# Layer norm of a vision tower: reciprocal rows in 64-wide tiles, merged copies and two products per group

## The chip, the cores and the metric

The kernel runs on one core of one Trainium2 chip. The metric is the time of one execution on the device in microseconds (us), the median of several runs. A core has TensorE (matrix products into PSUM, eight banks of 512 float32 columns on 128 partitions), VectorE, ScalarE, GpSimd and SyncE (which here only issues transfers). The engines run their own programs in order and meet at semaphores.

## The reference

A vision tower of 128 images. Each image becomes 64 patch tokens and a class token of width 128, and then passes two attentions and two feed-forward parts, each behind a layer norm and with a residual:

```python
h = _L0_tok_ref(x, ...)
h = h + _L0_attn_ref(_layernorm(h), ...)
h = h + _L0_ffn_ref(_layernorm(h), ...)      # 64 experts, top 2
h = h + _L1_attn_ref(_layernorm(h), ...)
h = h + _L1_ffn_ref(_layernorm(h), ...)      # 8 experts, top 2

def _layernorm(x, axis=-1, eps=1e-05):
    m = jnp.mean(x, axis=axis, keepdims=True)
    v = jnp.var(x, axis=axis, keepdims=True)
    return (x - m) / jnp.sqrt(v + eps)
```

There are 128 x 65 = 8320 tokens, and everything is float32 in this part.

## The kernel before, in words

The hidden state `h` lies in SBUF with the 128 features on the partitions and the 8320 tokens along the columns, and so does the normalised copy `xn`. The program is a row of stages, each in a block of its own which all engines leave before the next begins: the patch embedding, a small fold of weights (`fold_first`), `layer_norm` "a0", attention, `layer_norm` "f0", the routed feed-forward part, a second fold, `layer_norm` "a1", attention, `layer_norm` "f1" and the dense mixture of eight experts. `layer_norm` thus runs four times; the stage f0 also has transfers of later weights on SyncE's queue (L221), which its block waits for.

`layer_norm` takes ten groups of 832 tokens. A group g passes these steps. The features lie on the partitions, so sums over features are matrix products.

- `center` (TensorE, L229): two matmuls of 416 columns with `center_w` (identity minus 1/128) give the tokens minus their mean, in PSUM. They rotate over three banks, so each waits until ScalarE has copied the half group three halves earlier.
- copy (ScalarE, L273): two copies of 416 columns into `xc`, which has four buffers, each of a group. A copy of group g waits until VectorE has finished the product of group g-4.
- `deviation` of group g-1 (ScalarE, L265) stands next in ScalarE's order, then the square of group g (L281), which reads `xc`.
- `variance` (TensorE, L236): four matmuls of 208 columns with 32 columns of weights put the variance of each quarter of the group, repeated on 32 rows, on its own 32 partitions of bank 3. So a square root and a reciprocal of 208 columns serve 832 tokens.
- `inverse` (VectorE, L291): the reciprocal of the deviation, 208 columns.
- `spread` (TensorE, L245): four matmuls, each with 32 rows of weights and of `rstd`, spread the reciprocals over 128 partitions, into banks 4 to 7. It waits until the product of the group before has read them.
- `normalise` (VectorE, L296): one product of 832 columns, `xc` times the spread reciprocals, into `xn`.

Each engine's order is written out in its loop. TensorE: center(g), variance(g-1), spread(g-2). ScalarE: the copies of g, deviation(g-1), the square of g. VectorE: inverse(g), normalise(g-1). `since(engine, semaphore, value)` is a wait that is left out while the value is not positive.

In the trace a float32 matmul shows as two records (and two weight loads), so a group has four records of L229, eight of L236 and eight of L245.

Of the kernel before, what the change touches and what calls it, by code (L numbers as in the profile page):

```python
# [11 lines left out]
FP32 = mybir.dt.float32  # L12
U32 = mybir.dt.uint32
BF16 = mybir.dt.bfloat16
ALU = mybir.AluOpType
ACT = mybir.ActivationFunctionType
AX = mybir.AxisListType

P = 128
D = 128  # L20
# [157 lines left out]
            pipelined(dve, chunks, 2, 0, 2, step)  # L178


def layer_norm(nc, tag, tokens, h, xn, ps, center_w, mean_w, spread_w, loads=()):

    n = 208
    Q = 4  # L190
    QP = P // Q
    half = 2 * n
    groups = tokens // (Q * n)
    assert groups * Q * n == tokens
    SX = 4
    ctx, sb, sem = stage_scope(nc)
    with ctx:  # L197
        xc = sb(f"centered_{tag}", [P, SX, Q, n])
        sq = sb(f"squared_{tag}", [P, 2, Q, n])
        sd = sb(f"deviation_{tag}", [P, 2, n])  # L200
        rstd = sb(f"rstd_{tag}", [P, 2, n])
        eps = sb(f"eps_{tag}", [P, 1])
        warm = sb(f"warm_{tag}", [P, 1])
        eps_set, warmed = sem(f"eps_set_{tag}"), sem(f"warmed_{tag}")
        center_ps, copied = sem(f"center_ps_{tag}"), sem(f"copied_{tag}_s")
        squared, var_ps = sem(f"squared_{tag}_s"), sem(f"var_ps_{tag}")
        sd_done, rstd_done = sem(f"sd_done_{tag}"), sem(f"rstd_done_{tag}")
        spread_ps, normed = sem(f"spread_ps_{tag}"), sem(f"normed_{tag}")
        block = ctx.enter_context(nc.Block())

        def since(eng, sm, value):
            if value > 0:
                eng.wait_ge(sm, value)

        if loads:
            loaded = sem(f"weights_in_{tag}")

            @block.sync
            def _(sp):
                for dst, src in loads:  # L220
                    sp.dma_start(dst, src).then_inc(loaded, 16)  # L221
                sp.wait_ge(loaded, 16 * len(loads))

        @block.tensor
        def _(pe):
            def center(g):
                for q in (2 * g, 2 * g + 1):
                    since(pe, copied, q - 2)
                    nc.tensor.matmul(ps[:, q % 3, 0:half], center_w[:, :], h[:, q * half:(q + 1) * half],  # L229
                                     start=True, stop=True).then_inc(center_ps, 1)  # L230

            def variance(g):
                pe.wait_ge(squared, g + 1)
                since(pe, sd_done, g)
                for i in range(Q):
                    last = nc.tensor.matmul(ps[i * QP:(i + 1) * QP, 3, 0:n], mean_w[:, 0:QP],  # L236
                                            sq[:, g % 2, i, :], start=True, stop=True)
                last.then_inc(var_ps, 1)

            def spread(g):  # L240
                pe.wait_ge(rstd_done, g + 1)
                since(pe, normed, g)
                for i in range(Q):
                    rows = slice(i * QP, (i + 1) * QP)
                    last = nc.tensor.matmul(ps[:, 4 + i, 0:n], spread_w[rows, :], rstd[rows, g % 2, :],  # L245
                                            start=True, stop=True)
                last.then_inc(spread_ps, 1)

            for g in range(groups + 2):
                if g < groups:  # L250
                    center(g)
                if 1 <= g <= groups:
                    variance(g - 1)
                if g >= 2:
                    spread(g - 2)

        @block.scalar
        def _(act):
            act.wait_ge(eps_set, 1)
            nc.scalar.activation(warm[:, :], eps[:, :], ACT.Sqrt).then_inc(warmed, 1)  # L260

            def deviation(g):
                act.wait_ge(var_ps, g + 1)
                since(act, rstd_done, g - 1)
                nc.scalar.activation(sd[:, g % 2, :], ps[:, 3, 0:n], ACT.Sqrt, bias=eps[:, 0:1])\  # L265
                    .then_inc(sd_done, 1)

            for g in range(groups + 1):
                if g < groups:
                    since(act, normed, g - SX + 1)  # L270
                    for q in (2 * g, 2 * g + 1):
                        act.wait_ge(center_ps, q + 1)
                        nc.scalar.activation(xc[:, g % SX, 2 * (q % 2):2 * (q % 2) + 2, :],  # L273
                                             ps[:, q % 3, 0:half].rearrange("p (i n) -> p i n", n=n),
                                             ACT.Copy).then_inc(copied, 1)
                if g >= 1:
                    deviation(g - 1)
                if g < groups:
                    act.wait_ge(copied, 2 * g + 2)
                    since(act, var_ps, g - 1)  # L280
                    nc.scalar.activation(sq[:, g % 2], xc[:, g % SX], ACT.Square).then_inc(squared, 1)  # L281
            act.wait_ge(warmed, 1)

        @block.vector
        def _(dve):
            nc.vector.memset(eps[:, :], EPS).then_inc(eps_set, 1)

            def inverse(g):
                dve.wait_ge(sd_done, g + 1)
                since(dve, spread_ps, g - 1)  # L290
                nc.vector.reciprocal(rstd[:, g % 2, :], sd[:, g % 2, :]).then_inc(rstd_done, 1)  # L291

            def normalise(g):
                dve.wait_ge(copied, 2 * g + 2)
                dve.wait_ge(spread_ps, g + 1)
                nc.vector.tensor_tensor(xn[:, g * Q * n:(g + 1) * Q * n].rearrange("p (i n) -> p i n", n=n),  # L296
                                        xc[:, g % SX], ps[:, 4:4 + Q, 0:n], ALU.mult).then_inc(normed, 1)

            for g in range(groups + 1):
                if g < groups:  # L300
                    inverse(g)
                if g >= 1:
                    normalise(g - 1)
# [1163 lines left out]


def fold_first(nc, ps, mean_w, ident, w_v, alpha_col_raw, alphas, bv_col, w_out, b_out, b_out_all, b_q, neg_b_q,
               w_cls, dist_pair, spread_w, center_w):  # L1470

# [2 lines left out]
    ctx, sb, sem = stage_scope(nc)  # L1476
    with ctx:
# [4 lines left out]
        folded_ps, folded = sem("folded_ps"), sem("folded")  # L1482
# [24 lines left out]
        @block.vector  # L1507
        def _(dve):
            nc.vector.memset(mean_w[:, :], 1.0 / D).then_inc(folded, 1)
            nc.vector.memset(spread_w[:, :], 1.0 / 32).then_inc(folded, 1)  # L1510
            nc.vector.memset(dist_pair[:, :, :], 0.0).then_inc(folded, 1)
            nc.vector.tensor_scalar(neg_b_q[:, :], b_q, -1.0, None, ALU.mult).then_inc(folded, 1)
            dve.wait_ge(folded, 1)
# [9 lines left out]
            nc.vector.tensor_tensor(b_out_all[:, :], ps[:, 1, 0:1], b_out, ALU.add).then_inc(folded, 1)  # L1523
            dve.wait_ge(wcls_ps, 1)
            nc.vector.tensor_copy(w_cls[:, :], ps[:, 3, 0:D]).then_inc(folded, 1)
            dve.wait_ge(folded, 7)


def fold_second(nc, ps, ident, w_v, w_out, w_cls, wt_t, w_out2, w_dist):
# [34 lines left out]
def vit_tower(nc, A, images, out):  # L1564

    tokens = images * SEQ
    spent.clear()
    ctx = ExitStack()
    with ctx:
        ps = ctx.enter_context(nc.psum_tensor("ps", [P, 8, BANK], FP32))  # L1570
# [13 lines left out]
        xn = ctx.enter_context(nc.sbuf_tensor("xn", [P, tokens], FP32))  # L1584
        mean_w = ctx.enter_context(nc.sbuf_tensor("mean_w", [P, P], FP32))
        center_w = ctx.enter_context(nc.sbuf_tensor("center_w", [P, P], FP32))
        spread_w = ctx.enter_context(nc.sbuf_tensor("spread_w", [P, P], FP32))
        alphas_raw = ctx.enter_context(nc.sbuf_tensor("alphas_raw", [SEQ, ORDER, H], FP32))
        alphas = ctx.enter_context(nc.sbuf_tensor("alphas", [P, CH, ORDER], FP32))
        w_cls = ctx.enter_context(nc.sbuf_tensor("w_cls", [P, D], FP32))  # L1590
# [13 lines left out]
        with ExitStack() as patch_scope:  # L1604
            own_loads = []
            for name in ("w_tok", "b_tok", "pos", "cls"):
# [4 lines left out]
                        S["pos"], S["cls"], own_loads, first_loads)  # L1611
        fold_first(nc, ps, mean_w, S["ident"], S["a0_wqkv"][:, 2 * INNER:3 * INNER], S["a0_alpha_col"][:, :, :],
                   alphas, S["a0_bv"][:, :], S["a0_wout"], S["a0_bout"][:, :], b_out0, S["a0_bqk"][:, 0:CH],
                   neg_b_q, w_cls, dist_pair, spread_w, center_w)
        layer_norm(nc, "a0", tokens, h, xn, ps, center_w, mean_w, spread_w)
        attention(nc, "a0", images, h, xn, ps, S["ident"], S["a0_wqkv"], S["a0_wout"], S["a0_wout_sw"], b_out0,
                  neg_b_q[:, :], S["a0_bqk"][:, CH:2 * CH], w_cls, alphas, None, None, None, mean_w)
        rest = place([n for n in A if n.startswith(("f0_", "a1_", "f1_"))]
# [1 line left out]
        rest += swapped("a1_wout")  # L1620
        rest += [(dist_pair[i * PATCHES:(i + 1) * PATCHES, i, :], A["dist"][0][1:SEQ]) for i in range(2)]
        w_dist = ctx.enter_context(nc.sbuf_tensor("w_dist", [P, D], FP32))
        layer_norm(nc, "f0", tokens, h, xn, ps, center_w, mean_w, spread_w, rest)
        routed_mlp(nc, tokens, h, xn, ps, S["f0_router"], S["expert_ids"], S["before"], S["all_ones"], S["ident"],
                   S["f0_w1"], S["f0_b1"], S["f0_w2"], S["f0_b2"])
        fold_second(nc, ps, S["ident"], S["a1_wqkv"][:, 2 * INNER:3 * INNER], S["a1_wout"], w_cls,
                    S["a1_wt_t"], S["a1_wout2"], w_dist)
        layer_norm(nc, "a1", tokens, h, xn, ps, center_w, mean_w, spread_w)
        attention(nc, "a1", images, h, xn, ps, S["ident"], S["a1_wqkv"], S["a1_wout"], S["a1_wout_sw"],
                  S["a1_bout"], None, None, w_cls, None, w_dist, S["dist"], dist_pair, mean_w)  # L1630
        layer_norm(nc, "f1", tokens, h, xn, ps, center_w, mean_w, spread_w)
        dense_mixture(nc, tokens, h, xn, ps, S["ident"], S["f1_gate"], S["f1_gate_b"], S["expert_ids"],
                      S["f1_w1"], S["f1_b1"], S["f1_w2"], S["f1_b2"], out)

# [89 lines left out]
```

## Time and profile before

| | |
|---|---|
| runs | 2147.26, 2147.35 and 2153.36 us; median 2147.35 |
| profiled execution | 2147.26 us, span of the trace 2145.4 us |
| mean granted TensorE clock | 0.977 of full |
| busy over the span | PE 94%, PEld 72%, DVE 53%, ACT 48%, POOL 29% |
| the four layer norm stages | start at 297.23, 886.16, 1096.44 and 1561.40 us of the span |

PE is TensorE's matmuls, PEld its weight loads, DVE is VectorE, ACT ScalarE, POOL GpSimd. The busy shares are means over stages with different limits; what a change in `layer_norm` is worth must be read inside these four stages. L with a number is a line of the kernel, and names in rows have lost their digits (`rstd_a` is `rstd` in a0 or a1).

### The profile page before, as it was taken

The numbers are of one execution on the slowest core, as the hardware profiler recorded it, in microseconds if no ns is written. First come the engines' busy times: TensorE is split into PE (matmuls) and PEld (weight loads), VectorE is DVE, ScalarE is ACT, GpSimd is POOL, SyncE is SP. The second block draws the span as 40 slices with busy tenths as digits, with TensorE's granted clock in tenths as the row PEclk, the third lists the DMA queues.
The fourth block names the chain that finished last, engine by engine and source line by source line (L and its number), as shares of the span: only waits on it lengthen the run. The fifth ranks groups of instructions, "written<-read, shape, count | busy, mean of one in ns | idle before, by whom it ended". The sixth has DMA issues, their size and how long they took to land. (4 is left out here: it accounts for less than half of the span.)

```text
span 2145.4 us, 68990 instructions
## 1 busy us (share of the span) xinstructions
PE 2006.2 (94%) x27049; PEld 1536.5 (72%) x27049; DVE 1146.2 (53%) x3516; ACT 1036.3 (48%) x3106; POOL 629.5 (29%) x866
## 2 busy tenths in 40 slices
PE   6999997899999998789988999999979999999999
PEld 2444445667667766477756888888749999999998
DVE  0000036777777777466664555555455555555555
ACT  0000035565555555444455555555455555555555
POOL 0000004777777777201102343443300000000000
PEclk9999999999999999969999999999989999999999
DMA  8677700000000000200000000000000000000000
GB/s 319 270 290 298 297 14 2 4 3 3 3 3 3 3 3 4 89 1 1 1 1 2 2 2 2 2 2 2 2 1 9 9 7 8 7 7 9 7 9 9
DMA packets 22329, 91.81 MB, mean 43 GB/s; under 512 B 5093, under 2 KB 13549, under 8 KB 15597
## 3 DMA queue, kind: packets, MB, share of 16 engines
q1 hardware_dynamic: 20302, 86.00, 10.3%
q8 instruction: 179, 2.93, 0.6%
q10 hardware_dynamic: 1822, 2.68, 0.4%
q14 instruction: 26, 0.21, 0.0%
HBM read 84.41 MB, written 4.26 MB: 41 GB/s over the span
## 5 line engine op out<-in xcount | busy, mean ns | idle before, releaser
L1383 ACT ACTIVATE hidden_m<-ps,s_f_b 128x128 f32<-128x128 f32 x1040 | 296.3, 368 | 224.4 <-PE ps L1326 220.8
L808 PE MATMUL ps<-xn,s_a_wqkv 128*128 128x260 f32 x1024 | 289.3, 406 | 11.5 <-ACT qk_a L554 7.4
L1326 PE MATMUL ps<-xn,s_f_w 128*128 (+1 forms) x2080 | 286.5, 282 | 1.4 <-ACT hidden_m L1383 1.4
L153 PE MATMUL ps<-x_chunk,s_w_tok 128*128 128x512 f32 x576 | 253.0, 598 | 21.4 <-DMA s_cls<-in_cls 21.4
L1462 DVE SCALAR_TENSOR_TENSOR acc_m<-ps,weights_m,acc_m 128x128 f32<-128x128 f32 x520 | 182.3, 351 | 151.0 <-ACT acc_m L1406 102.0
L1326 PEld LDWEIGHTS ps<-xn,s_f_w 128*128 128x128 f32 x2080 | 254.1, 193 | 9.4 <-ACT hidden_m L1383 1.6
L1338 PE MATMUL ps<-s_f_w,hidden_m 128*128 128x128 f32 x2080 | 253.6, 275 | 0.0
L1338 PEld LDWEIGHTS ps<-s_f_w,hidden_m 128*128 128x128 f32 x2080 | 242.6, 192 | 1.6
L153 PEld LDWEIGHTS ps<-x_chunk,s_w_tok 128*128 128x128 f32 x576 | 108.8, 191 | 163.7 <-issue 142.4
L808 PEld LDWEIGHTS ps<-xn,s_a_wqkv 128*128 128x128 f32 x1024 | 176.1, 192 | 57.9 <-ACT qk_a L554 20.2
L1312 POOL COPY xn_tile_m<-xn 128x128 f32 (+1 forms) x65 | 19.1, 293 | 536.0 <-PE ps L1365 494.2
L627 ACT ACTIVATE e_a<-e_a 128x585 f32<-128x585 f32 (+1 forms) x128 | 85.2, 665 | 182.6 <-DVE e_a L719 93.8
L566 ACT ACTIVATE resT_a<-ps 128x260 f32<-128x260 f32 x256 | 84.6, 383 | 144.9 <-PE ps L825 120.4
L173 DVE SCALAR_TENSOR_TENSOR h<-ps,s_b_tok,s_pos 128x512 f32 (+1 forms) x16 | 12.0, 750 | 257.4 <-PE ps L155 257.4
L1488 ACT ACT_TABLE_LOAD x1 | 1.3, 1283 | 291.3 <-PEq L100 291.3
L890 PE MATMUL ps<-s_a_wqkv,xn_pair_a 128*64 128x256 f32 x1024 | 139.3, 392 | 2.2 <-issue 1.0
L707 DVE TENSOR_REDUCE neg_max_a<-ps 128x8 f32<-128x520 f32 x128 | 89.4, 698 | 93.8 <-PE ps L786 93.8
L526 POOL TENSOR_TENSOR prob_a<-e_a,inv_sum_a 128x512 f32<-128x512 f32 x64 | 66.7, 1042 | 246.9 <-DVE inv_sum_a L750 179.8
L848 PE MATMUL ps<-horner_a,probT_a 64*64 64x64 f32 x2048 | 108.8, 219 | 5.4 <-issue 5.3
L848 PE MATMUL ps<-dv_a,probT_a 64*64 64x64 f32 x2048 | 106.3, 219 | 6.3 <-issue 3.3
L858 PE MATMUL ps<-probT_a,horner_a 64*64 64x65 f32 x2048 | 109.2, 224 | 1.5 <-DVE horner_a L666 1.5
L456 POOL MEMSET cls_queries_a<- 128x1040 f32 x2 | 1.9, 966 | 369.2 <-POOLq L197 369.2
(196 smaller groups left out, 4165.3 us busy)
## 6 DMA issues: line engine op xcount, KB each, us to landing
x_chunk<-in_x_main SPq DMA_DIRECT2D x48, 1536.0 KB, 9.4
out<-acc_m SPq DMA_DIRECT2D x65, 64.0 KB, 1.5
s_f_w<-in_f_w SPq DMA_DIRECT2D x2, 1024.0 KB
x_chunk<-in_x_tail SPq DMA_DIRECT2D x16, 96.0 KB, 12.5
s_w_tok<-in_w_tok ACTq DMA_DIRECT2D x1, 1216.0 KB, 9.4
s_a_wqkv<-in_a_wqkv ACTq DMA_DIRECT2D x1, 768.0 KB
s_a_wqkv<-in_a_wqkv SPq DMA_DIRECT2D x1, 768.0 KB
s_f_w<-in_f_w SPq DMA_DIRECT2D x2, 256.0 KB
```

The costliest lines, as they stand in the source:

```text
L153: nc.tensor.matmul(ps[:, a.slot, :], w_tok[:, k, :], xb[:, a.slot, k, :], start=(k == 0), stop=False)
L566: nc.scalar.activation(res_t[:, k // 2, :, at[0], at[1], :], ps[:, R_BANK[i], 0:CH * SEQ].rearrange("p (c q) -> p c q", q=SEQ), ACT.Copy). ...
L627: nc.scalar.activation(columns(e_of(t), t.even), columns(e_of(t), t.even), ACT.Exp, scale=-SCALE)\
L707: last = nc.vector.tensor_reduce(neg_max[:, :, 0:CH], score(), AX.X, ALU.min)
L808: nc.tensor.matmul(ps[:, QK_BANK[i], 0:QUAD], w_qkv[:, c * P:(c + 1) * P], xn[:, t.h * QUAD:(t.h + 1) * QUAD], start=True, stop=True).then ...
L848: last = nc.tensor.matmul(ps[rows, 2 + n, col:col + DH], pt[rows, k, c, i, 1:SEQ], values[rows, i, c, :], start=True, stop=True)
L858: last = nc.tensor.matmul(ps[other, R_BANK[i], c * SEQ:c * SEQ + cols], values[rows, (t.j - 6) % 2, i, c, :], pt[rows, k, c, i, 0:cols], s ...
L890: last = nc.tensor.matmul(ps[b * DH:(b + 1) * DH, V_BANK, i * CH * DH:(i + 1) * CH * DH] .rearrange("p (c d) -> p c d", c=CH), xs[:, k, i ...
L1326: last = nc.tensor.matmul(ps[:, b % 2, i * P:i * P + n], w1[:, c * P:(c + 1) * P], xn[:, bass.ds(a.index * n, n)], start=True, stop=True)
L1338: last = nc.tensor.matmul(ps[0:n, 2 + b, (e % 4) * D:(e % 4 + 1) * D], hid[:, a.slot, c, :], w2[:, c, :], start=(f == 0), stop=(f == F1 // ...
L1383: last = nc.scalar.activation(hid[:, a.slot, c, :], ps[:, b % 2, i * P:i * P + n], ACT.Relu, bias=b1[:, c:c + 1])
L1462: nc.vector.scalar_tensor_tensor(out=acc[0:n, sl, :], in0=ps[0:n, 2 + e // 4, (e % 4) * D:(e % 4 + 1) * D], scalar=wt[0:n, sl, e:e + 1], i ...
```

## The change

`variance` and `spread` use 64-wide tiles. In `variance` four matmuls go to two halves of the partitions: for b = 0, 1 and a = 0, 1 the weights `pick_mean[:, b, :]` hold 1/128 in 32 of 64 columns and zero in the other 32, and the two b accumulate in one place. In `spread` the rows of a half (64) are used with `pick_spread`, once for each b, so that each half group ends in one bank, contiguous. The square reads PSUM, the two copies become one over two banks, the deviation stands behind copy and square, `xc` has three buffers, the centred group has two banks of its own in each of two turns, the variance alternates between banks 4 and 5, and the product is two instructions of 416 columns. `fold_first` fills the two new tables.

```diff
-    SX = 4
+    QP = P // 2
-        xc = sb(f"centered_{tag}", [P, SX, Q, n])
+        xc = sb(f"centered_{tag}", [P, 3, 2, half])
...
             def center(g):
-                for q in (2 * g, 2 * g + 1):
-                    since(pe, copied, q - 2)
-                    nc.tensor.matmul(ps[:, q % 3, 0:half], center_w[:, :], h[:, q * half:(q + 1) * half],
-                                     start=True, stop=True).then_inc(center_ps, 1)
+                since(pe, copied, g - 1)
+                since(pe, squared, g - 1)
+                for k in range(2):
+                    last = nc.tensor.matmul(ps[:, g % 2 * 2 + k, 0:half], center_w[:, :], columns(h, g, k),
+                                            start=True, stop=True)
+                last.then_inc(center_ps, 1)
             def variance(g):
                 pe.wait_ge(squared, g + 1)
-                since(pe, sd_done, g)
-                for i in range(Q):
-                    last = nc.tensor.matmul(ps[i * QP:(i + 1) * QP, 3, 0:n], mean_w[:, 0:QP],
-                                            sq[:, g % 2, i, :], start=True, stop=True)
+                since(pe, sd_done, g - 1)
+                for b in range(2):
+                    for a in range(2):
+                        last = nc.tensor.matmul(ps[a * QP:(a + 1) * QP, 4 + g % 2, 0:n], pick_mean[:, b, :],
+                                                sq[:, g % 2, a, b * n:(b + 1) * n], start=(b == 0), stop=(b == 1))
                 last.then_inc(var_ps, 1)
             def spread(g):
                 pe.wait_ge(rstd_done, g + 1)
-                since(pe, normed, g)
-                for i in range(Q):
-                    rows = slice(i * QP, (i + 1) * QP)
-                    last = nc.tensor.matmul(ps[:, 4 + i, 0:n], spread_w[rows, :], rstd[rows, g % 2, :],
-                                            start=True, stop=True)
-                last.then_inc(spread_ps, 1)
+                since(pe, normed, 2 * g)
+                for b in range(2):
+                    for a in range(2):
+                        rows = slice(a * QP, (a + 1) * QP)
+                        last = nc.tensor.matmul(ps[:, 6 + a, b * n:(b + 1) * n], pick_spread[rows, b, :],
+                                                rstd[rows, g % 2, :], start=True, stop=True)
+                        if b:
+                            last.then_inc(spread_ps, 1)
...
             for g in range(groups + 1):
                 if g < groups:
-                    since(act, normed, g - SX + 1)
-                    for q in (2 * g, 2 * g + 1):
-                        act.wait_ge(center_ps, q + 1)
-                        nc.scalar.activation(xc[:, g % SX, 2 * (q % 2):2 * (q % 2) + 2, :],
-                                             ps[:, q % 3, 0:half].rearrange("p (i n) -> p i n", n=n),
-                                             ACT.Copy).then_inc(copied, 1)
+                    act.wait_ge(center_ps, g + 1)
+                    since(act, normed, 2 * g - 4)
+                    two = slice(g % 2 * 2, g % 2 * 2 + 2)
+                    nc.scalar.activation(xc[:, g % 3, :, :], ps[:, two, 0:half], ACT.Copy).then_inc(copied, 1)
+                    since(act, var_ps, g - 1)
+                    nc.scalar.activation(sq[:, g % 2, :, :], ps[:, two, 0:half], ACT.Square).then_inc(squared, 1)
                 if g >= 1:
                     deviation(g - 1)
-                if g < groups:
-                    act.wait_ge(copied, 2 * g + 2)
-                    since(act, var_ps, g - 1)
-                    nc.scalar.activation(sq[:, g % 2], xc[:, g % SX], ACT.Square).then_inc(squared, 1)
...
             def inverse(g):
                 dve.wait_ge(sd_done, g + 1)
-                since(dve, spread_ps, g - 1)
+                since(dve, spread_ps, 2 * g - 2)
...
             def normalise(g):
-                dve.wait_ge(copied, 2 * g + 2)
-                dve.wait_ge(spread_ps, g + 1)
-                nc.vector.tensor_tensor(xn[:, g * Q * n:(g + 1) * Q * n].rearrange("p (i n) -> p i n", n=n),
-                                        xc[:, g % SX], ps[:, 4:4 + Q, 0:n], ALU.mult).then_inc(normed, 1)
+                dve.wait_ge(copied, g + 1)
+                for k in range(2):
+                    dve.wait_ge(spread_ps, 2 * g + k + 1)
+                    nc.vector.tensor_tensor(columns(xn, g, k), xc[:, g % 3, k, :], ps[:, 6 + k, 0:half],
+                                            ALU.mult).then_inc(normed, 1)
...
+        def columns(t, g, k):
+            return t[:, g * Q * n + k * half:g * Q * n + (k + 1) * half]
...
             nc.vector.memset(mean_w[:, :], 1.0 / D).then_inc(folded, 1)
-            nc.vector.memset(spread_w[:, :], 1.0 / 32).then_inc(folded, 1)
+            nc.vector.memset(pick_mean[:, :, :], 0.0).then_inc(folded, 1)
+            nc.vector.memset(pick_spread[:, :, :], 0.0).then_inc(folded, 1)
+            dve.wait_ge(folded, 3)
+            for b in range(2):
+                nc.vector.memset(pick_mean[:, b, b * 32:(b + 1) * 32], 1.0 / D).then_inc(folded, 1)
+                for a in range(2):
+                    nc.vector.memset(pick_spread[a * 64 + b * 32:a * 64 + (b + 1) * 32, b, :], 1.0 / 32)\
+                        .then_inc(folded, 1)
```

## Rows read from the trace of the kernel before

**Rows 1.** Windows: length, busy us of PE, PEld, DVE, ACT, POOL, PEclk, DMA, GB/s.

```profile
297.23:332.01 34.78, 29.19 (x200) 12.84 (x200) 23.41 (x21) 23.72 (x42) 0.00 (x0) 0.89 0.01 1
886.16:921.73 35.57, 29.99 (x200) 13.07 (x200) 23.41 (x21) 23.86 (x42) 0.00 (x0) 0.88 0.40 132
1096.44:1129.69 33.25, 27.52 (x200) 11.99 (x200) 23.41 (x21) 23.34 (x42) 0.00 (x0) 0.96 0.00 1
1561.40:1597.21 35.81, 30.26 (x200) 13.09 (x200) 23.41 (x21) 23.84 (x42) 0.00 (x0) 0.88 0.00 1
340.00:352.00 12.00, 8.31 (x135) 5.37 (x134) 7.82 (x28) 8.11 (x20) 4.12 (x6) 1.00 0.00 1
328.00:332.00 4.00, 1.26 (x14) 0.55 (x8) 2.65 (x3) 0.00 (x0) 0.00 (x0) 0.53 0.02 4
```

**Rows 2.** Timeline, middle of stage a0: start us, us, instruction, idle before it.

```profile
312.31 0.96 DVE L296 TENSOR_TENSOR xn<-centered_a,ps 128x832 f32<-128x832 f32 x1
...
313.42 0.63 PE L245 MATMUL ps<-rstd_a,spread_w 32*128 32x208 f32 x8 [0.34 <-DVE xn L296]
...
313.99 1.66 PE L229 MATMUL ps<-h,center_w 128*128 128x416 f32 x4
...
315.58 0.56 PE L236 MATMUL ps<-squared_a,mean_w 128*32 128x208 f32 x8
...
316.09 0.63 PE L245 MATMUL ps<-rstd_a,spread_w 32*128 32x208 f32 x8
316.21 0.43 ACT L265 ACTIVATE deviation_a<-ps,eps_a 128x208 f32<-128x208 f32 x1
...
316.67 1.45 DVE L291 RECIPROCAL rstd_a<-deviation_a 128x208 f32<-128x208 f32 x1 [0.73 <-ACT deviation_a L265]
...
318.04 0.96 DVE L296 TENSOR_TENSOR xn<-centered_a,ps 128x832 f32<-128x832 f32 x1
```

**Rows 3.** Timeline, the start of stage a0.

```profile
297.23 4.88 PE L229 MATMUL ps<-h,center_w 128*128 128x416 f32 x8 [0.86 <-PEq L1477]
...
300.92 0.90 ACT L281 ACTIVATE squared_a<-centered_a 128x832 f32<-128x832 f32 x1
...
301.73 0.94 ACT L273 ACTIVATE centered_a<-ps 128x416 f32<-128x416 f32 x2
...
302.04 0.56 PE L236 MATMUL ps<-squared_a,mean_w 128*32 128x208 f32 x8
...
306.58 0.96 DVE L296 TENSOR_TENSOR xn<-centered_a,ps 128x832 f32<-128x832 f32 x1
```

**Rows 4.** Timeline, the end of stage a0.

```profile
326.44 0.96 DVE L296 TENSOR_TENSOR xn<-centered_a,ps 128x832 f32<-128x832 f32 x1
...
329.79 1.07 PE L245 MATMUL ps<-rstd_a,spread_w 32*128 32x208 f32 x8 [1.60 <-DVE xn L296]
...
330.99 1.02 DVE L296 TENSOR_TENSOR xn<-centered_a,ps 128x832 f32<-128x832 f32 x1 [1.35 <-PE ps L245]
```

**Rows 5.** Timeline, a burst of the attention on 128x64 tiles.

```profile
343.10 1.08 PE L890 MATMUL ps<-s_a_wqkv,xn_pair_a 128*64 128x256 f32 x8
```

**Rows 6.** Groups by line and form: count, busy us, mean ns, idle before.

```profile
L591 ACT ACTIVATE v_raw_a<-ps 128x512 f32<-128x512 f32 x64 | 38.2, 597 | 29.7 <-PE ps L890 29.2 <-POOL v_alpha_a L514 0.5
...
L701 DVE TENSOR_TENSOR h<-ps,h 128x260 f32 x26 | 11.1, 428 | 44.9 <-PE ps L961 44.9
```

**Rows 7.** Timeline, ScalarE waiting for VectorE in the attention.

```profile
343.72 0.28 DVE L719 TENSOR_SCALAR e_a<-ps,neg_max_a 128x65 f32<-128x65 f32 x1
...
344.03 0.69 ACT L627 ACTIVATE e_a<-e_a 128x585 f32<-128x585 f32 x1 [1.97 <-DVE e_a L719]
```

**Rows 8.** Timeline, VectorE in the first fold.

```profile
291.59 0.17 DVE L1510 MEMSET spread_w<- 128x128 f32 x1
291.73 0.17 DVE L1511 MEMSET dist_pair<- 128x130 f32 x1
...
292.89 0.17 DVE L1516 TENSOR_REDUCE alpha_sum<-alphas 128x4 f32<-128x12 f32 x1 [0.78 <-ACT alphas L1488]
```

More of the change, by code:

```diff
@@ L178, in _, with layer_norm @@
             pipelined(dve, chunks, 2, 0, 2, step)
-def layer_norm(nc, tag, tokens, h, xn, ps, center_w, mean_w, spread_w, loads=()):
+def layer_norm(nc, tag, tokens, h, xn, ps, center_w, pick_mean, pick_spread, loads=()):
     n = 208
     Q = 4
-    QP = P // Q
+    QP = P // 2
     half = 2 * n
@@ L194, in layer_norm @@
     assert groups * Q * n == tokens
-    SX = 4
     ctx, sb, sem = stage_scope(nc)
     with ctx:
-        xc = sb(f"centered_{tag}", [P, SX, Q, n])
-        sq = sb(f"squared_{tag}", [P, 2, Q, n])
+        xc = sb(f"centered_{tag}", [P, 3, 2, half])
+        sq = sb(f"squared_{tag}", [P, 2, 2, half])
         sd = sb(f"deviation_{tag}", [P, 2, n])
@@ L264, in deviation @@
                 since(act, rstd_done, g - 1)
-                nc.scalar.activation(sd[:, g % 2, :], ps[:, 3, 0:n], ACT.Sqrt, bias=eps[:, 0:1])\
+                nc.scalar.activation(sd[:, g % 2, :], ps[:, 4 + g % 2, 0:n], ACT.Sqrt, bias=eps[:, 0:1])\
                     .then_inc(sd_done, 1)
@@ L1469, in fold_first @@
 def fold_first(nc, ps, mean_w, ident, w_v, alpha_col_raw, alphas, bv_col, w_out, b_out, b_out_all, b_q, neg_b_q,
-               w_cls, dist_pair, spread_w, center_w):
+               w_cls, dist_pair, pick_mean, pick_spread, center_w):
     ctx, sb, sem = stage_scope(nc)
@@ L1525, in _ @@
             nc.vector.tensor_copy(w_cls[:, :], ps[:, 3, 0:D]).then_inc(folded, 1)
-            dve.wait_ge(folded, 7)
+            dve.wait_ge(folded, 14)
 def fold_second(nc, ps, ident, w_v, w_out, w_cls, wt_t, w_out2, w_dist):
@@ L1586, in vit_tower @@
         center_w = ctx.enter_context(nc.sbuf_tensor("center_w", [P, P], FP32))
-        spread_w = ctx.enter_context(nc.sbuf_tensor("spread_w", [P, P], FP32))
+        pick_mean = ctx.enter_context(nc.sbuf_tensor("pick_mean", [P, 2, 64], FP32))
+        pick_spread = ctx.enter_context(nc.sbuf_tensor("pick_spread", [P, 2, D], FP32))
         alphas_raw = ctx.enter_context(nc.sbuf_tensor("alphas_raw", [SEQ, ORDER, H], FP32))
@@ L1613, in vit_tower @@
                    alphas, S["a0_bv"][:, :], S["a0_wout"], S["a0_bout"][:, :], b_out0, S["a0_bqk"][:, 0:CH],
-                   neg_b_q, w_cls, dist_pair, spread_w, center_w)
-        layer_norm(nc, "a0", tokens, h, xn, ps, center_w, mean_w, spread_w)
+                   neg_b_q, w_cls, dist_pair, pick_mean, pick_spread, center_w)
+        layer_norm(nc, "a0", tokens, h, xn, ps, center_w, pick_mean, pick_spread)
         attention(nc, "a0", images, h, xn, ps, S["ident"], S["a0_wqkv"], S["a0_wout"], S["a0_wout_sw"], b_out0,
@@ L1622, in vit_tower @@
         w_dist = ctx.enter_context(nc.sbuf_tensor("w_dist", [P, D], FP32))
-        layer_norm(nc, "f0", tokens, h, xn, ps, center_w, mean_w, spread_w, rest)
+        layer_norm(nc, "f0", tokens, h, xn, ps, center_w, pick_mean, pick_spread, rest)
         routed_mlp(nc, tokens, h, xn, ps, S["f0_router"], S["expert_ids"], S["before"], S["all_ones"], S["ident"],
@@ L1627, in vit_tower @@
                     S["a1_wt_t"], S["a1_wout2"], w_dist)
-        layer_norm(nc, "a1", tokens, h, xn, ps, center_w, mean_w, spread_w)
+        layer_norm(nc, "a1", tokens, h, xn, ps, center_w, pick_mean, pick_spread)
         attention(nc, "a1", images, h, xn, ps, S["ident"], S["a1_wqkv"], S["a1_wout"], S["a1_wout_sw"],
                   S["a1_bout"], None, None, w_cls, None, w_dist, S["dist"], dist_pair, mean_w)
-        layer_norm(nc, "f1", tokens, h, xn, ps, center_w, mean_w, spread_w)
+        layer_norm(nc, "f1", tokens, h, xn, ps, center_w, pick_mean, pick_spread)
         dense_mixture(nc, tokens, h, xn, ps, S["ident"], S["f1_gate"], S["f1_gate_b"], S["expert_ids"],
```

## The prediction

> **What bounds the kernel now.** I read the page first, to see which engines are busy, then the windows of the four normalisation stages, because the diff touches them and a few small instructions of the fold before the first one. [rows 1] gives the four stages, from the first centring matmul to the end of the last product: 34.78, 35.57, 33.25 and 35.81 us, 139.4 us in all, with no engine shared with other work. Each stage is a block of its own, so what one gains or loses moves the end of the kernel by as much. TensorE is busy 83% of a stage, VectorE 67 to 70%, ScalarE 67 to 70%; none is full, so an order of waits sets the pace, and the timeline must say which.
>
> I write C, V and S for TensorE's centring, variance and spread matmuls of a group, Cp, Q and D for ScalarE's copy, square and deviation (square root), R and N for VectorE's reciprocal and product. [rows 2] is one turn in the timeline: N(2) 312.31, S(3) 313.42, C(6) 313.99, V(5) 315.58, D(5) 316.21, R(5) 316.67, N(4) 318.04. The steps are 1.11, 0.57, 1.59, 0.63, 0.46 and 1.37 us, 5.73 in all, for two groups: 2.87 us a group. The seven groups from N(0) at 306.58 [rows 3] to N(7) at 326.44 [rows 4] took 19.86 us, 2.84 each, so this loop is the bound. It goes through TensorE (its order is C, V, S), through D, which waits for V, and through VectorE, where R(g) stands ahead of N(g-1). TensorE alone would need 0.57 + 1.59 + 0.51 = 2.67 us (the last is V at 315.58 to the next S at 316.09, [rows 2]).
>
> **TensorE's part of the change.** V and S were four matmuls on four 32-wide tiles, eight records of 208 columns that run side by side. Now there are again four matmuls, but on 64-wide tiles, so two run side by side and two rounds follow each other. A record of C streams 416 columns in about 0.35 us (1.66 us for four with the tail of 0.27, [rows 2]), so 208 columns take 0.17. V and S each gain one round of two records: 0.35 us. The nearest row is the attention's 128x64 tile: eight records of 256 columns took 1.08 us [rows 5], which is four steps of 0.213 plus 0.22, as two side by side would. V to S becomes 0.51 + 0.35 = 0.86, S to C 0.92, and TensorE's own need 0.92 + 1.59 + 0.86 = 3.37 us a group. That alone is more than today's 2.84. Bounds: nothing extra (all tiles as parallel as before) to 0.35 each.
>
> Rule of the Trainium skill, TensorEngine Tiling (Array Packing), section "Tiling Modes": 64-wide configurations have two independent tiles where 32-wide ones have four. The trace agrees, by the 1.08 us of the attention's tiles.
>
> **ScalarE's part.** Two copies of 416 become one of 832, the square reads PSUM instead of the copy, and D moves behind both. The square of 832 lasts 0.89 us and the next instruction starts 0.78 to 0.81 us after it (300.92 to 301.73, [rows 3]); a copy from PSUM of 512 lasts 0.60 [rows 6] and of 416 0.52, which puts one of 832 at 0.85 to 0.89. I take 0.80 from Cp to Q and 0.80 from Q to D; bounds 0.74 to 0.94 (today's two copies) and 0.78 to 0.85. D's own 0.43 us and the 0.46 to R do not change.
>
> The Trainium skill, VectorE: DVE Perf Modes, section "The TRN2 errata — SBUF-src ops pay a fixed extra latency per instruction", gives ScalarE a fixed 224 cycles from SBUF and 172 from PSUM, at 1.2 GHz. An estimate from that page: the square becomes 0.04 us shorter, about 1.2 us over the 28 turns counted below. The rows do not separate the two sources, and the sum does without it.
>
> **VectorE's part.** One product of 832 (0.96 us) becomes two of 416. A product of 260 columns lasts 0.43 us [rows 6]. Behind an instruction that is still running, VectorE starts 0.08 us early (R lasts 1.45, N starts after 1.37). So 0.45 to the second half and 0.53 to 0.58 for it: I take 1.00 us from N's start to its end; bounds 0.96 and 1.15 (two unoverlapped).
>
> **Where the waits now close.** Some waits get looser (C has four banks for two groups, V and D have two) and two get tighter. The first: D(g-1) now stands behind Cp(g) and Q(g). The second matters more: the copies have three buffers, not four, so Cp(g) waits for N(g-3), where it waited for N(g-4). What is queued behind the waiting Cp(g) on ScalarE is Q(g) and then D(g-1); for D(g-1) waits R(g-1), and N(g-2) stands behind R(g-1). So N(g-3), Cp(g), Q(g), D(g-1), R(g-1), N(g-2) is a loop that advances one group only:
> N start to end 1.00; VectorE's end to ScalarE's start 0.04 (344.00 to 344.03 where ScalarE waits for VectorE, [rows 7]); Cp 0.80; Q 0.80; D 0.46; R 1.37. Sum 4.47 us a group, against 2.84. It is longer than TensorE's 3.37, so S, C and V lie beside it with 1.1 us to spare. With the lower bounds it is 0.96 + 0.03 + 0.74 + 0.78 + 0.46 + 1.37 = 4.34, with the upper ones (0.10 for the hand-over) 4.87.
>
> **The sum for one stage** (first one). Start: V(0) at 302.04 as now [rows 3], since the square's end is hardly moved. C(2) 0.86 later, Cp(2) 1.70 after C(2) begins (as 313.99 plus the four records' 1.66 and a short hand-over), then Q, D(1), R(1), N(0): 302.04 + 0.86 + 1.70 + 0.80 + 0.80 + 0.46 + 1.37 = 308.03, against 306.58: +1.45. Middle: seven turns, 7 x 4.47 = 31.29 against 19.86: +11.43. Tail: now N(7) 326.44 to the end of N(9) at 332.01, 5.57 us [rows 4]. It becomes 2.27 to N(8), 1.13 to S(9), 1.55 to 1.90 for S(9) with its second round (1.20 now, at the half clock which [rows 1] shows for 328 to 332), 1.05 for the last product: 6.0 to 6.35, I take +0.6. Together +13.5 us. The other stages have the same instructions; where the clock is already full at the start, the start costs 0.3 more, which I leave out. Four stages: +54.0 us.
>
> **The fold.** Seven more VectorE instructions, six of them short memsets behind a wait for its own two; memsets of 128 columns start 0.14 us apart. About 0.28 for the 256-column one, 0.2 for the wait, 0.2 and 4 x 0.14 for the rest: 1.2 us, in front of a reduction that now idles 0.78 us for ScalarE [rows 8]. +0.5 us; bounds 0 and 1.2. The table sizes in SBUF and the loads beside the second stage change nothing: a longer stage covers them more.
>
> 54.5 us onto the profiled execution's 2147.26 us (span 2145.4) gives 2201.8; the median, 2147.35, is the same within 0.1. Forecast 2202 us.
>
> **Rivals.**
> (a) The buffer wait does not bind and only the moved D counts. Then the loop over two groups is 1.15 + 0.92 + 1.70 + 0.80 + 0.80 + 0.46 + 1.37 = 7.20, 3.60 a group: +0.76 x 28 = 21, with start and tail +30 us, 2177. For it: today the copy's wait, for N(g-4), costs nothing, for the loop of [rows 2] does not pass through it. Against: today's loop lets N run two groups behind, the new one cannot. 5%.
> (b) TensorE falls to its half level inside the loop. It would idle 1.1 of 4.47 us, and [rows 1] shows 0.53 for the tail, where it worked 1.26 of 4 us. At half level a group needs (1.39 + 0.69 + 0.69) x 2 + 0.6 = 6.1 us, 1.7 more than the loop: if it held throughout, 28 x 1.7 = 47 us more, 2249. Against: the attention worked 8.31 of 12 us at a granted 1.00 [rows 1], and a TensorE at half level would be full: at the stage's start it was full at the half level (eight records of C in 4.88 us, [rows 3]) and then got the full one (four in 1.66, [rows 2]). 4%.
> (c) Faster. The looser waits let TensorE run freely and the 64-wide rounds cost nothing: 2.67 us a group, -0.17 x 40 = -7 us, 2140. It decides only if the two rounds take under 0.17 us together and Cp(g) finds its buffer free. Against: the attention's row, and the loop above is by program order. 2%.
> (d) No change: the longer steps fall into ScalarE's and VectorE's idle time (some 30% of each), 2147. Idle time in a loop is what a longer step removes only if the step is outside the loop; these are inside. 2%.
>
> **How the numbers follow.** The main case holds 87%. Its own range: 28 turns by -0.13 to +0.40 us are -4 to +11 us, starts and tails 4 x (-0.5 to +0.7), the fold -0.5 to +0.7: 2195 to 2216. I take 2192 to 2216, a little lower for a shorter square and start. The measurement tells about 0.3%, 6.4 us, from no change. Slower by more: the main case, (a) and (b), 0.96; within: 0.02; faster: 0.02.
>
> **What would show it.** Products N of successive groups 4.3 to 4.9 us apart in the middle; ScalarE's copy idle until VectorE's product, over 2 us each; no time lost by C; eight records of V in about 0.9 us; stages of about 48 us. Copies released by TensorE instead and 3.6 us would be (a); a granted clock well under 0.9 in the middle of a stage (b); about 2.7 us (c). I am wrong if the copy is not found waiting for the product.

## The result, and the profile after

The changed kernel takes 2203.96 us (median; 2201.12 to 2206.64), the kernel before 2147.31: a ratio of 1.0256, 95% interval 1.0233 to 1.0281, slower by 2.6%. The forecast was 2202 us with a range of 2192 to 2216. The profiled execution has 2203.22 us, with a span of 2201.4 where before had 2145.4.

Windows of the four layer norm stages, from the first centring matmul to the end of the last product, then a stretch in the middle of the first (columns as in [rows 1]), in the changed kernel:

```profile
298.81:347.84 49.03, 37.70 (x200) 20.38 (x200) 24.16 (x31) 20.86 (x32) 0.00 (x0) 0.88 0.00 1
901.05:949.88 48.83, 37.32 (x200) 20.07 (x200) 24.00 (x31) 20.97 (x32) 0.00 (x0) 0.92 0.31 96
1124.56:1171.14 46.58, 34.73 (x200) 18.80 (x200) 24.01 (x31) 20.86 (x32) 0.00 (x0) 0.97 0.00 1
1603.06:1653.18 50.12, 38.62 (x200) 20.70 (x200) 24.16 (x31) 20.97 (x32) 0.00 (x0) 0.87 0.00 1
314.00:332.00 18.00, 13.78 (x82) 7.38 (x80) 9.73 (x14) 7.77 (x12) 0.00 (x0) 1.00 0.00 0
```

The stages grew by 14.25, 13.26, 13.33 and 14.31 us against [rows 1]: 55.15 of the 56.0 us that the span grew. VectorE's busy time in a stage rose by 0.6 to 0.8 us and ScalarE's fell by 2.5 to 3; TensorE's rose by 7 to 8.5, and yet it is idle for 23% of the middle. What grew most is the waiting of the other two: in each stage VectorE is idle 13 to 14 us longer, ScalarE 16 to 17. The turn that answers to [rows 2] says what they wait for. It is the timeline of the changed kernel in the middle of a0; L232, L241 and L251 are centre, variance and spread, L280, L282 and L272 copy, square and deviation, L294 and L300 reciprocal and product (here and below the weight loads, PEld, are left out):

```profile
313.96 1.02 DVE L300 TENSOR_TENSOR xn<-centered_a,ps 128x416 f32<-128x416 f32 x2
315.07 0.86 ACT L280 ACTIVATE centered_a<-ps 128x832 f32<-128x832 f32 x1 [2.51 <-DVE xn L300]
315.13 0.97 PE L251 MATMUL ps<-rstd_a,pick_spread 64*128 64x208 f32 x8 [1.04 <-DVE xn L300]
315.83 0.86 ACT L282 ACTIVATE squared_a<-ps 128x832 f32<-128x832 f32 x1
316.03 1.66 PE L232 MATMUL ps<-h,center_w 128*128 128x416 f32 x4
316.58 0.44 ACT L272 ACTIVATE deviation_a<-ps,eps_a 128x208 f32<-128x208 f32 x1
317.05 1.45 DVE L294 RECIPROCAL rstd_a<-deviation_a 128x208 f32<-128x208 f32 x1 [2.07 <-ACT deviation_a L272]
317.62 0.92 PE L241 MATMUL ps<-squared_a,pick_mean 128*64 128x208 f32 x8
318.42 1.02 DVE L300 TENSOR_TENSOR xn<-centered_a,ps 128x416 f32<-128x416 f32 x2
```

Each step starts when the one before it ends or hands over: product 313.96, copy 315.07, square 315.83, deviation 316.58, reciprocal 317.05, next product 318.42. That is one group in 4.46 us, where [rows 2] needed 5.73 us for two. The sign to read is the bracket of the copy: ScalarE sat idle for 2.51 us until VectorE's product let go of a buffer. In the first stage this happens at seven copies, those of groups 3 to 9, 17.6 us in all; the first three groups find an empty buffer.

The end of the same stage answers to [rows 4]:

```profile
340.70 1.02 DVE L300 TENSOR_TENSOR xn<-centered_a,ps 128x416 f32<-128x416 f32 x2
341.64 1.45 DVE L294 RECIPROCAL rstd_a<-deviation_a 128x208 f32<-128x208 f32 x1
341.87 1.76 PE L251 MATMUL ps<-rstd_a,pick_spread 64*128 64x208 f32 x8 [1.39 <-DVE xn L300]
343.70 1.09 DVE L300 TENSOR_TENSOR xn<-centered_a,ps 128x416 f32<-128x416 f32 x2 [0.61 <-PE ps L251]
344.93 1.76 PE L251 MATMUL ps<-rstd_a,pick_spread 64*128 64x208 f32 x8 [1.30 <-DVE xn L300]
346.76 1.08 DVE L300 TENSOR_TENSOR xn<-centered_a,ps 128x416 f32<-128x416 f32 x2 [1.97 <-PE ps L251]
```

The window over this end, from the last reciprocal on:

```profile
341.80:347.84 6.04, 3.52 (x16) 2.46 (x16) 3.45 (x5) 0.00 (x0) 0.00 (x0) 0.50 0.00 0
```

Its granted clock is 0.50. The last two spreads take 1.76 us each, where one in the middle takes 0.97, and the products wait for them. The fourth stage ends in the same way. In the second and third the last spread but one takes 0.97 us again and only the last one is slow (1.76 and 1.55).

### The profile page after: what moved, and what is told of

Read it like the earlier page. It is cut to its first block and busy times, and to the rows that moved or that the text cites. A ratio compares the mean times of both kernels' runs of the same rounds, so it can differ in the third digit from the quotient of the medians.

```text
span 2201.4 us, 68997 instructions
## 1 busy us (share of the span) xinstructions
PE 2037.7 (93%) x27049; PEld 1565.9 (71%) x27049; DVE 1150.6 (52%) x3563; ACT 1025.3 (47%) x3066; POOL 629.5 (29%) x866
```

## The experiments

The runs were made in three sessions, each on one chip, and each ratio is to the kernel before in the same session (medians 2149.47, 2149.13 and 2146.68 us); so differences in microseconds between sessions are uncertain by 2 to 3 us. "Period" is the time from one product to the next in the middle of the first stage; "stages" is the sum of the four windows of a run's profile (139.41 us before, 194.56 changed).

**Undo the waits one by one in the changed kernel.** First the fourth buffer:

```diff
-        xc = sb(f"centered_{tag}", [P, 3, 2, half])
+        xc = sb(f"centered_{tag}", [P, 4, 2, half])
...
-                    since(act, normed, 2 * g - 4)
+                    since(act, normed, 2 * g - 6)
```

(and the index `g % 3` becomes `g % 4`.)

> The changed kernel, only with four buffers for the centred group again, so the copy of g waits for the product of g-4. If the one-group loop through that buffer sets the 4.46 us a group (my theory), the next loop takes over: product to spread 1.17, spread to centre 0.90, centre to copy 1.70, copy to square 0.76, square to deviation 0.75, to reciprocal 0.47, to product 1.37, that is 7.12 us for two groups, 3.56 a group, and 28 turns give back about 25 us: 2179 us. If only the moved deviation counted, or the second rounds of the 64-wide tiles did, the buffer would give nothing: 2204 us, 4.46 us a group.

Measured: 2173.71 us, ratio 1.0114 (1.0097 to 1.0131); stages 165.37 us. Timeline of the run with four buffers:

```profile
314.19 1.02 DVE L300 TENSOR_TENSOR xn<-centered_a,ps 128x416 f32<-128x416 f32 x2
...
314.44 0.86 ACT L280 ACTIVATE centered_a<-ps 128x832 f32<-128x832 f32 x1 [1.65 <-PE ps L232]
...
317.78 1.02 DVE L300 TENSOR_TENSOR xn<-centered_a,ps 128x416 f32<-128x416 f32 x2
...
321.30 1.02 DVE L300 TENSOR_TENSOR xn<-centered_a,ps 128x416 f32<-128x416 f32 x2
```

The copy is now released by TensorE, and two groups take 7.11 us, as expected (7.12). The time fell by 30 us, 5 more than the 25 expected from the middle. The ends give 3.1 us of it: in this run's first two stages the last two spreads were 0.97 us long, none 1.76, so these ends ran at the full level.

Then the deviation's place, with three buffers kept:

```diff
-                    since(act, var_ps, g - 1)
-                    nc.scalar.activation(sq[:, g % 2, :, :], ps[:, two, 0:half], ACT.Square).then_inc(squared, 1)
                 if g >= 1:
                     deviation(g - 1)
+                if g < groups:
+                    since(act, var_ps, g - 1)
+                    nc.scalar.activation(sq[:, g % 2, :, :], ps[:, two, 0:half], ACT.Square).then_inc(squared, 1)
```

> The changed kernel, only with the deviation of g-1 back between the copy and the square of g; three buffers stay. My theory: the loop stays a one-group loop but without the square, 1.11 + 0.76 + 0.47 + 1.37 = 3.71 us a group, 0.75 less in 28 turns and at the four starts, about -24 us: 2180 us. If the tiles of TensorE are what costs, no change (2204). If the moved deviation alone made the loss, all of it but the tiles' part comes back and the period falls to TensorE's 3.37 us: 2171 us.

Measured: 2177.28 us, ratio 1.0132 (1.0115 to 1.0149); stages 167.72 us; products at 313.70, 317.41 and 321.11, a period of 3.71 us. The copy still waits for VectorE, 1.76 us each time: the same loop, shorter by the square. Both at once:

> The changed kernel with four buffers and the deviation ahead of the square. My theory: the waits then ask for 6.48 us for two groups, 3.24 a group, and TensorE's own row of centre, variance, spread (1.60 + 0.87 + 0.90 = 3.37) becomes the bound: 3.4 us a group, about 33 us less than the changed kernel: 2171 us, 24 above the kernel before. That rest is the price of the second rounds. If the second rounds cost nothing in time, it comes to 2.8 us a group and 2150 us.

Measured: 2167.20 us, ratio 1.0086 (1.0069 to 1.0103); stages 155.84 us; period 3.35 us, and TensorE's matmuls are busy 10.00 of 10 us in the middle. The window of that run:

```profile
311.00:321.00 10.00, 10.00 (x61) 5.39 (x61) 7.11 (x10) 6.10 (x10) 0.00 (x0) 1.00 0.01 2
```

The waits no longer bind, TensorE is the bound. Three steps, three different bounds, each within 0.02 us of the period that its sum gave.

**The tiles alone, in the kernel before.** Only the 64-wide variance and spread with their tables; the core of the diff:

```diff
-                for i in range(Q):
-                    last = nc.tensor.matmul(ps[i * QP:(i + 1) * QP, 3, 0:n], mean_w[:, 0:QP],
-                                            sq[:, g % 2, i, :], start=True, stop=True)
+                for b in range(2):
+                    for a in range(2):
+                        last = nc.tensor.matmul(ps[a * QP:(a + 1) * QP, 3, 0:n], pick_mean[:, b, :],
+                                                sq[:, g % 2, 2 * a + b, :], start=(b == 0), stop=(b == 1))
```

> The kernel before, only with the 64-wide tiles of variance and spread (and the tables they need): four buffers, two copies, deviation ahead of the square, one product of 832, old banks. My theory: TensorE's row of 3.37 us a group is the bound, as in the run with both undone: 3.4 us a group, +0.55 in 28 turns, about 1 us at each start and tail, 1.1 us in the fold: 2167 us. If the tiles were the main cost of the change, this kernel is near 2204; if they cost nothing, 2148.

Measured: 2163.68 us, ratio 1.0068 (1.0051 to 1.0085); stages 155.54 us, +16.1. Timeline of that run (L237 variance, L247 spread):

```profile
313.72 0.92 PE L237 MATMUL ps<-squared_a,pick_mean 128*64 128x208 f32 x8
314.57 0.97 PE L247 MATMUL ps<-rstd_a,pick_spread 64*128 64x208 f32 x8
...
315.47 1.66 PE L229 MATMUL ps<-h,center_w 128*128 128x416 f32 x4
...
317.07 0.92 PE L237 MATMUL ps<-squared_a,pick_mean 128*64 128x208 f32 x8
```

The row 0.85 + 0.90 + 1.60 = 3.35 has no gap. Against [rows 2] the variance costs 0.36 us more and the spread 0.34: one more round each. The stages are within 0.3 us of those of the run before it (155.84), so the merged copies, the square from PSUM and the split product together are worth nothing that shows as soon as the waits are undone: they lie beside TensorE.

**The waits alone, in the kernel before.** No tile is touched: three buffers, and the deviation behind the square.

```diff
-    SX = 4
+    SX = 3
...
-                if g >= 1:
-                    deviation(g - 1)
                 if g < groups:
                     act.wait_ge(copied, 2 * g + 2)
                     since(act, var_ps, g - 1)
                     nc.scalar.activation(sq[:, g % 2], xc[:, g % SX], ACT.Square).then_inc(squared, 1)
+                if g >= 1:
+                    deviation(g - 1)
```

> The kernel before, tiles and all, only with three buffers for the centred group and the deviation of g-1 behind the square of g. If the order and the buffer alone make the long loop, it appears here with no change on TensorE: product and hand-over 1.06, two copies 0.98, square 0.80, deviation 0.46, reciprocal 1.37, 4.67 us a group against 2.84: +51 us in 28 turns and some 4 at the starts: 2202 us. If the 64-wide tiles or the split product were needed for the loss, it stays under 2165.

Measured: 2203.13 us, ratio 1.0261 (1.0246 to 1.0277); stages 191.65 us. Timeline of that run (L279 is the square):

```profile
313.85 0.96 DVE L296 TENSOR_TENSOR xn<-centered_a,ps 128x832 f32<-128x832 f32 x1
314.85 0.93 ACT L273 ACTIVATE centered_a<-ps 128x416 f32<-128x416 f32 x2 [2.40 <-DVE xn L296]
...
315.80 0.90 ACT L279 ACTIVATE squared_a<-centered_a 128x832 f32<-128x832 f32 x1
316.61 0.42 ACT L265 ACTIVATE deviation_a<-ps,eps_a 128x208 f32<-128x208 f32 x1
317.05 1.45 DVE L291 RECIPROCAL rstd_a<-deviation_a 128x208 f32<-128x208 f32 x1 [2.24 <-ACT deviation_a L265]
...
318.42 0.96 DVE L296 TENSOR_TENSOR xn<-centered_a,ps 128x832 f32<-128x832 f32 x1
```

That is 4.57 us a group, where 4.67 was expected: two copies take 0.95 us from start to the square's start, and the product with its hand-over 1.00. The old kernel with one buffer less and the deviation moved is as slow as the whole change, whose ratio is 1.0256. Each half by itself, the buffer first:

> The kernel before with three buffers for the centred group and nothing else. My theory: the one-group loop without the square, 1.06 + 0.94 + 0.46 + 1.37 = 3.83 us a group, +28 us: 2175 us. The rival, that the third buffer is enough because a copy's wait is met early today: 2147 us.

Measured: 2170.87 us, ratio 1.0106 (1.0090 to 1.0121); stages 162.39 us; products at 310.16, 313.81 and 317.45, a period of 3.65, not 3.83. The deviation starts 0.81 us after the first of the two copies here, and I had taken 0.94; the product with its hand-over took 1.00, and I had taken 1.06.

> The kernel before with the deviation of g-1 behind the square of g and nothing else. My theory: the two-group loop gets ScalarE's steps in place of the variance, 1.11 + 0.57 + 1.70 + 0.52 + 0.80 + 0.46 + 1.37 = 6.53, 3.27 us a group, +12 us in 28 turns and 3 at the starts: 2163 us. If the moved deviation is hidden by ScalarE's idle time: 2148 us.

Measured: 2164.35 us, ratio 1.0072 (1.0056 to 1.0087); stages 154.60 us; products at 313.07 and 319.61 for two groups, 3.27 a group as expected. The two halves by themselves cost 23.0 and 15.2 us of stages and together 52.2: the square enters a loop of two groups in one case, which adds 0.40 us a group, and a loop of one group in the other, where it counts whole (from 3.65 to 4.57, 0.92 us).

**A faster order.** TensorE gets the spread one group later and ahead of the variance:

```diff
-            for g in range(groups + 2):
+            for g in range(groups + 3):
                 if g < groups:
                     center(g)
+                if g >= 3:
+                    spread(g - 3)
                 if 1 <= g <= groups:
                     variance(g - 1)
-                if g >= 2:
-                    spread(g - 2)
```

> A try at a faster kernel: the kernel before with TensorE's order centre(g), spread(g-3), variance(g-1). The centre then no longer stands between a spread and the variance that the next reciprocals wait for; the two-group loop falls to about 1.11 + 0.56 + 0.63 + 0.46 + 1.37 = 4.13, 2.07 a group, and TensorE's own row of 2.67 us binds: -0.17 us in 28 turns, -5 us, against about 1 us lost at each start: 2143 to 2148 us. If another loop, through the single copies of the spread's banks, takes over, it is no faster than 2147 us.

Measured: 2143.55 us, ratio 0.9976 (0.9967 to 0.9985); stages 133.98 us. In the middle TensorE is busy 13.00 of 13 us and the period is 2.65 us: the loop of [rows 2] is cut, since the centre no longer stands in it. The last step takes the end:

```diff
-                since(pe, normed, g)
+                first = 4 if g < groups - 1 else 0
+                if first:
+                    since(pe, normed, g)
+                else:
+                    pe.wait_ge(copied, 2 * groups)
+                    pe.wait_ge(sd_done, groups)
...
-                    last = nc.tensor.matmul(ps[:, 4 + i, 0:n], spread_w[rows, :], rstd[rows, g % 2, :],
+                    last = nc.tensor.matmul(ps[:, first + i, 0:n], spread_w[rows, :], rstd[rows, g % 2, :],
```

(and the product reads the same banks.)

> The faster order of the run before (spread a group later), and the last spread of a stage goes to banks 0 to 3, which are free by then, so it waits for its reciprocals only and not for the product of group 8. In that run the last product began 2.31 us after the one before; now it can follow after the last reciprocal's 1.50 and the spread's 0.7 to 1.2, about 1.0 us earlier in each of four stages: -4 us, 2139 us where the run before had 2143.5. If the last spread is bound by the reciprocal and a half clock, it gains under 0.3 us a stage and the time stays at 2143.

Measured: 2135.33 us, ratio 0.9942 (0.9929 to 0.9955); stages 128.00 us. Timeline of that run's end (L250 spread, L302 product):

```profile
327.91 1.93 DVE L302 TENSOR_TENSOR xn<-centered_a,ps 128x832 f32<-128x832 f32 x2
328.05 0.63 PE L250 MATMUL ps<-rstd_a,spread_w 32*128 32x208 f32 x8 [0.63 <-DVE rstd_a L296]
```

The last two products run back to back, and the last spread takes 0.63 us where [rows 4] has 1.07. The step gained 6.0 us of stages where I expected 4. Three stages gained 0.96 to 1.26 us each, close to the 1.0 expected; the fourth gained 2.54, since both of its last spreads had run at the half level in the run before and neither does here. Why they do not is not shown: it is not the shorter gap alone, for in the third stage the last spread took 1.07 us at a granted clock of 0.50 after a gap of only 0.19. This kernel is faster than the one before and than the changed one.

**The fills of the tables.** The changed kernel with the eight memsets behind the product that TensorE waits for:

```diff
-            nc.vector.memset(pick_mean[:, :, :], 0.0).then_inc(folded, 1)
...
             nc.vector.tensor_tensor(wv_t[:, :, :], ps[:, 2, :].rearrange("p (c f) -> p c f", c=CH),
                                     asum[:, :].unsqueeze(2).to_broadcast([P, CH, D]), ALU.mult).then_inc(wvt_sb, 1)
+            nc.vector.memset(pick_mean[:, :, :], 0.0).then_inc(folded, 1)
...
```

> The changed kernel with the fills of the two tables moved behind the product that TensorE waits for in the first fold. If the fills cost 1.1 us there, the first layer norm begins about 1 us earlier behind the fold's start: 5.8 to 5.9 us after it instead of 6.9; the stages stay as they are, about 2203 us in all. If they were hidden, the fold keeps its length.

Measured, in a single run: 2204.76 us; 6.61 us from the fold's start (292.54) to the first centring matmul (299.15), against 6.96 in the changed kernel and 5.88 in the kernel before. So only 0.35 us came back, and the expectation missed. TensorE's first product of the fold did start early again, 1.96 us after the fold's start (2.65 in the changed kernel), but the granted clock over it was 0.50, against 0.65 there and 0.94 in the kernel before. The profiles of the other runs part the two. Where that product lasted as long as here (1.86 to 1.87 us), three kernels with the fills ahead of it have 7.30 or 7.31 us (four buffers, deviation first, tiles alone), and three without these tables have 6.60 (deviation last, both waits, spread later). So the fills cost 0.7 us, and moving them gives that back. The rest differs from run to run with the clock over this product: 5.66 to 6.60 us without the tables, 6.63 to 7.31 with their fills ahead of it.

## Why the prediction was right

The loop of waits carried it, and the runs show that it is what made the kernel slow. That the number is so close is partly luck, in the loop and in the sum.

- The loop through the third buffer: 4.47 us predicted, 4.46 measured, and it vanishes with the fourth buffer. Inside it errors cancelled: ScalarE's two steps were 0.76 and 0.75 instead of 0.80 each (the second below its stated bound of 0.78), the two half products 1.02 instead of 1.00, and the hand-over from VectorE to ScalarE 0.09 to 0.10 instead of 0.04. The seven turns from N(0) at 309.50 to N(7) at 340.70 took 31.20 us (31.29 predicted).
- The start: N(0) came 10.69 us after the first centring matmul, 9.35 before, +1.34 against +1.45.
- The end was mis-sized. I had +0.6 us; from 340.70 to 347.84 it is 7.14 against 5.57, +1.57. I let only the last spread run at the half level. In this stage the last two did, each with a second round that costs double there; the fourth stage has +1.59. In the second and third, where only the last spread was slow, as I had it, the end grew by 0.80 and 0.57.
- The fold was mis-sized: +0.5 predicted, +1.08 measured, of which 0.7 is the fills and the rest the clock described above.
- TensorE's second rounds: 0.35 us each predicted, 0.36 and 0.34 measured. They cost nothing in the middle of the changed kernel, where TensorE has 1.04 us to spare a group; they do count in its ends. Once the waits are undone the tiles cost 16.1 us of stages.
- Four stages: +54.0 predicted, +55.15 measured. The seven turns were 0.4 us too high over the four stages and the starts 0.5; the ends were 2.1 too low. With the fold, errors of -0.9 and +2.7 us partly cancel.

Rival (a), the moved deviation alone, fell with the run with four buffers: 3.56 us a group is near the 3.60 that it described, and it appears only there. Rival (b), a half clock in the middle, fell by the window 314 to 332: granted clock 1.00 with TensorE busy 77%. The half level did come, but at the ends. Rival (c) fell twice: the rounds are not free, and the copy is not released early. For rival (d), ScalarE's and VectorE's idle time was in the loop and hid nothing.

The square went from 0.889 us out of SBUF to 0.861 out of PSUM (means in a0 and a1), 0.028 shorter. By the estimate from the Trainium skill's figures for ScalarE's two sources (VectorE: DVE Perf Modes, "The TRN2 errata — SBUF-src ops pay a fixed extra latency per instruction") it would be 0.04 us: the direction agrees, the measured size decides.

In every group of the middle TensorE stood idle for 1.04 us before a spread, and with the fourth buffer it was busy 9.56 of 10 us. The Trainium skill, Perfetto Trace Analysis, section "Optimization Strategy", says that the same gap repeating on the engine that should be saturated can mean that there are too few buffers. The trace agrees.

## What to carry to other kernels

When a buffer count or an instruction's place changes, write the loop of waits out once and divide its length by the number of groups that it spans; here one buffer less, with the square now ahead of the deviation, turned a two-group loop of 5.7 us into a one-group loop of 4.5. Work that an engine has time for is still paid if it stands in such a loop, and the same work costs about twice as much in a one-group loop as in a two-group one. Where a loop is found, look for an instruction that stands in it only by its engine's program order: moving the spread by one group gave 0.2%, and free banks for the last group another 0.3%.

## What the runs showed of the hardware that I had not expected

- TensorE's clock level can weigh more at the end of a stage than a second round of work: the same eight records of a spread took 0.97 us at the full level (2.4 GHz) and 1.76 at the half one (1.2 GHz), and 0.63 and 1.07 for the 32-row form. Which level an end got changed from kernel to kernel and from stage to stage, and the gap before a spread does not tell it: in the changed kernel the last spread but one took 1.76 us after a gap of 1.39 in the first stage and 0.97 after a gap of 1.92 in the second. What decides it stays open.
- A float32 copy or square of 832 columns out of PSUM on ScalarE takes 0.86 us and lets the next one start after 0.75 to 0.76; two copies of 416, one right behind the other, need 0.93 to 0.96. With the waits undone, merging them saved ScalarE's time and no time of the kernel. In the one-group loop it counts: copy and square step in 0.76 and 0.75 us there, against 0.95 and 0.81 with two copies and the square out of SBUF, of which the split product gives back 0.11 (4.46 us a group against 4.57).
